# Cross-attention on eight cores: the row maxima are transposed before they are negated and split

## The chip, the cores and the metric

One Trainium2 chip, all eight of its cores, one program on each. A core has five engines that run their own queues and meet by semaphores: TensorE (PE, with its weight loads shown apart as PEld), VectorE (DVE), ScalarE (ACT), GpSimd (POOL) and SyncE (SP, which issues transfers here). The time of a run is the device time of the slowest core, in microseconds.

## The reference, cut to what matters

Grouped-query cross-attention with a residual and a layer norm: 4 batches, 1024 query rows and 1024 keys each, 8 key/value groups of 4 heads, head size 32.

```python
q = hidden_state @ Wq + bq
k = encoder_hidden_state @ Wk + bk
v = encoder_hidden_state @ Wv + bv
...
scores = jnp.einsum('bkgld,bksd->bkgls', q, k) * scale
scores = scores + encoder_attention_mask[:, :, None, :, :]
attn = jax.nn.softmax(scores, axis=-1)
out = jnp.einsum('bkgls,bksd->bkgld', attn, v)
out = out.transpose(0, 3, 1, 2, 4).reshape(b, l, H)
out = out @ Wo + bo
x = out + hidden_state
mu = jnp.mean(x, axis=-1, keepdims=True)
var = jnp.var(x, axis=-1, keepdims=True)
return (x - mu) * jax.lax.rsqrt(var + EPS) * gamma + beta
```

The softmax needs the maximum of each row of scores before it exponentiates: that maximum is what the change is about. The mask of this input is zero.

## The kernel before, in words

A core takes 512 query rows of one batch and all of its 1024 keys. First come the projections of keys, queries and values, each as three products of high and low parts. Then a loop of eight rounds (x = 0 to 7, one for each group of four heads) of eight steps (s = 0 to 7, one for each tile of 128 keys), in which everything is interleaved by hand.

**Two score passes.** `score_q` (L415) makes scores with queries on the partitions, into the banks `sc_q`; VectorE adds the mask and takes each row's maximum in one instruction (L816, `junk<-sc_q,mask_q`). A round has 16 such rows of tiles (4 tiles of queries by 4 heads), and `ROWS_AT` spreads them so that they run about a round ahead. `score_k` (L469) makes the scores again with keys on the partitions, into `sc_k`. Its contraction has 98 rows: 96 of high and low parts, and two in which the negated maximum stands as a high and a low part. So the exponential (ACT, L675) reads scores from which the maximum is already taken off. `times_v` (L480) multiplies by the values into the left half of the bank pair `out_misc`; the right half, `misc`, is shared by several things below.

**How a maximum gets there.** `split_max` (VectorE, L825 and L827) negates the 16 columns and makes the low part, after row 15 of the next round, in step 4. `turn_max` (PE, L422) transposes high and low parts into `misc` in step 6. `read_max` (ACT, L657) copies 32 rows out, and `max_ready` is raised. `store_max` (SP, L312) sends two transfers into `q_stack`, and the next round's first `score_k` waits for them (`nm_loaded`).

**What else meets these steps.** `q_terms` (PE, L381) projects queries for a later round into `misc`, a quarter at a time in steps 6, 7, 0 and 1; its first quarter waits until `misc` is free of the maxima:

```python
if part == 0:
    pe.wait_ge(wq_lo_done, m + 1)
    if m >= 2:
        pe.wait_ge(max_ready, m - 1)
```

The sums of the exponentials (`sum_keys`, L494) go to `misc` in step 5; VectorE's `invert` (L836 to L840, `sums_t`) reads them and `sums_read` lets `turn_max` write. `split_wq` (VectorE, L773, `wq_lo`) stands in step 4 behind `split_max`. `scale_out` (VectorE, L846, `o_n`) stands in step 6, in front of that step's two row maxima. POOL adds tiles of `probs` (L747), 128x1024 at a time, with hardly a pause.

The order on each engine is the program's order: there is no scheduler.

## Time and profile before

| | |
|---|---|
| median of three runs | 410.27 us (405.71 to 411.19) |
| the profiled execution: its time | 408.34 us |
| its span, slowest core (core 3) | 406.6 us |
| spans of the eight cores | 396.8 to 406.6 us |
| PE busy | 371.2 us (91%) |
| DVE busy | 306.6 us (75%) |
| POOL busy | 228.7 us (56%) |
| ACT busy | 196.3 us (48%) |

Busy is the share of the span in which an engine ran an instruction; a matmul's end is modelled, so a PE that is busy is not a PE at its peak. The page is that of the slowest core, but all eight have a trace, and the rows below are from core 1 and core 3. In a row of a timeline the first number is the start, the second the duration; "x2" means two instructions merged, and the bracket at the end says how long the engine was idle before it and what ended that.

### The profile page before, as it was taken

What the parts mean: (1) busy time and instruction counts of PE and PEld (TensorE: products, weight loads), DVE (VectorE), ACT (ScalarE), POOL (GpSimd) and SP (SyncE); (2) the same over time, 40 slices, a digit from 0 to 9 for tenths busy, and PEclk for the clock granted to TensorE, in tenths of its full rate; (3) what the DMA queues carried; (4) which work ended last, traced back from release to release, by engine and by line L of the source; (5) the groups of instructions that cost most, each with busy time, mean ns of one, the idle gap of its engine ahead of it and who ended that gap; (6) DMA issues with size and microseconds to landing.
All of it is one profiled execution on the core that took longest, in us unless ns stands there. A gap on an engine that the chain in (4) does not pass through costs nothing.

```text
span 406.6 us, 5090 instructions; the slowest of 8 cores (396.8 to 406.6 us)
## 1 busy us (share of the span) xinstructions
PE 371.2 (91%) x1826; PEld 226.8 (56%) x1826; DVE 306.6 (75%) x440; ACT 196.3 (48%) x356; POOL 228.7 (56%) x93
## 2 busy tenths in 40 slices
PE   2999969979999989999999999999799799999992
PEld 1887859965546536644553563464244233377881
DVE  2676448946878896889888887888797855994984
ACT  4666501024666554573666466456276576622000
POOL 0000600000699999499799969979957929980000
PEclk9988999989999997999999999999899889999998
DMA  7999996900230230041014004004078050000121
GB/s 191 285 307 308 293 246 163 241 6 3 85 99 0 70 80 36 2 129 55 1 58 126 0 1 131 2 2 129 0 245 327 1 210 0 2 0 2 52 103 52
DMA packets 17709, 41.06 MB, mean 101 GB/s; under 512 B 2448, under 2 KB 3984, under 8 KB 17424
## 3 DMA queue, kind: packets, MB, share of 16 engines
q1 hardware_dynamic: 17680, 40.71, 33.4%
q8 instruction: 14, 0.23, 0.2%
q14 instruction: 15, 0.12, 0.1%
HBM read 31.79 MB, written 8.39 MB: 99 GB/s over the span
## 4 chain that ended last, share of the span: by engine, by line
PE 55%; DMA 17%; DVE 16%; SPq 5%; issue 5%; ACT 1%; DVEq 0%
PE sc_k L469 13%; PE out_misc L480 11%; PE sc_q L415 11%; PE out_misc L381 7%; DMA q_scratch<-q_out_lo 5%; DMA ctx_raw<-ctxT 4%; DVE junk L816 4%; PE sc_q L561 3%; PE out_misc L561 3%; PE sc_k L561 3%; DMA wq_raw<-wq 3%; DMA k_scratch<-k_out_lo 3%; DMA q_stack<-q_scratch 2%; PE out_misc L494 2%; DVE o_n L846 2%
## 5 line engine op out<-in xcount | busy, mean ns | idle before, releaser
L747 POOL TENSOR_TENSOR probs<-probs 128x1024 f32<-128x1024 f32 x84 | 209.3, 2512 | 94.5 <-PE out_misc L480 74.8
L816 DVE CUSTOM_DVE_ANT_0 junk<-sc_q,mask_q 128x1024 bf16<-128x1024 f32 x128 | 152.8, 1220 | 44.9 <-PE sc_q L415 35.5
L675 ACT ACTIVATE probs<-sc_k 128x512 f32<-128x512 f32 x236 | 128.3, 596 | 93.9 <-PE sc_k L469 93.4
L469 PE MATMUL sc_k<-q_stack,k_stack 98*128 98x512 f32 x236 | 87.6, 445 | 2.9 <-ACT probs L675 2.9
L415 PE MATMUL sc_q<-k_stack,q_stack 96*128 96x512 f32 x256 | 77.6, 407 | 8.6 <-DVE row_max L816 7.4
L469 PEld LDWEIGHTS sc_k<-q_stack,k_stack 98*128 98x128 f32 x236 | 39.9, 191 | 76.4 <-ACT probs L675 63.1
L480 PE MATMUL out_misc<-probs,v_sb 128*32 128x512 f32 x512 | 70.9, 626 | 0.1
L415 PEld LDWEIGHTS sc_q<-k_stack,q_stack 96*128 96x128 f32 x256 | 47.3, 193 | 23.3 <-DVE row_max L816 11.8
L740 POOL MEMSET k_stack<- 2x8192 f32 x1 | 6.9, 6937 | 41.0 <-DVE wv_lo L801 41.0
L859 DVE TENSOR_TENSOR probs<-probs 128x1024 f32<-128x1024 f32 x14 | 19.0, 1393 | 3.6 <-PE out_misc L480 3.6
L396 PE MATMUL sc_q<-ctx_hi,wk_hi 128*128 128x512 f32 x32 | 14.5, 453 | 7.8 <-ACT ctx_hi L625 7.8
L480 PEld LDWEIGHTS out_misc<-probs,v_sb 128*32 128x32 f32 x512 | 10.3, 110 | 20.1 <-issue 18.8
L602 ACT ACTIVATE wq_hi<-wq_raw 128x1024 fp32r<-128x1024 f32 x8 | 8.5, 1059 | 26.8 <-DMA wq_raw<-wq 26.7
L381 PE MATMUL out_misc<-x_hi,wq_hi 128*128 128x512 f32 x48 | 19.6, 408 | 0.0
L381 PE MATMUL out_misc<-x_hi,wq_lo 128*128 128x512 f32 x48 | 19.5, 407 | 0.0
L381 PE MATMUL out_misc<-x_lo,wq_hi 128*128 128x512 f32 x48 | 19.3, 403 | 0.0
L734 ACT ACTIVATE std<-mv,eps 128x1 f32<-128x1 f32 x4 | 1.2, 296 | 31.2 <-DVE mv L964 31.2
L795 DVE TENSOR_TENSOR ctx_lo<-ctx_raw,ctx_hi 128x512 fp32r<-128x512 f32 x16 | 10.9, 692 | 6.6 <-ACT ctx_hi L625 6.4
L846 DVE TENSOR_TENSOR o_n<-o_raw,sums_t 128x512 f32<-128x512 f32 x8 | 15.2, 1894 | 0.1
L561 PE MATMUL sc_q<-over_probs,k_stack 128*128 128x512 f32 x60 | 14.1, 391 | 0.3 <-DVE over_probs L875 0.3
L396 PE MATMUL sc_q<-ctx_hi,wk_lo 128*128 128x512 f32 x32 | 14.3, 448 | 0.0
L836 DVE STREAM_TRANSPOSE sums_t<-out_misc 128x512 f32<-128x512 f32 x8 | 5.7, 711 | 10.6 <-PE out_misc L494 10.6
(105 smaller groups left out, 492.3 us busy)
## 6 DMA issues: line engine op xcount, KB each, us to landing
q_stack<-q_scratch SPq DMA_DIRECT2D x24, 256.0 KB, 4.1
ctx_raw<-ctxT SPq DMA_DIRECT2D x16, 256.0 KB, 9.3
wq_raw<-wq SPq DMA_DIRECT2D x8, 512.0 KB, 5.2
wo_raw<-wo SPq DMA_DIRECT2D x8, 512.0 KB, 8.4
x_raw<-xT SPq DMA_DIRECT2D x4, 512.0 KB, 10.1
mask_q<-mask SPq DMA_DIRECT2D x4, 512.0 KB, 8.7
q_scratch<-q_out_hi SPq DMA_DIRECT2D x8, 256.0 KB, 2.1
q_scratch<-q_out_lo SPq DMA_DIRECT2D x8, 256.0 KB, 2.5
```

The lines of the kernel that those rows point to most:

```text
L381: last = nc.tensor.matmul(q_bank(m), (wq_hi, wq_lo)[w][wq_slot(m)][:, k], a[:, k], start=n == 0, stop=n == len(terms) - 1)
L396: nc.tensor.matmul(bank[2 * m + f], w[:, k, m * P:(m + 1) * P], ctx_hi[:, k, keys], start=k == 0 and n == 0, stop=False)
L415: last = nc.tensor.matmul(sc_q[r % 2][:, f * CH:(f + 1) * CH], q_stack[x % 3][0:R3, h, t * P:(t + 1) * P], k_stack[0:R3, x, f * CH:(f + 1) ...
L469: nc.tensor.matmul(k_bank(x, s, h), k_stack[0:R, x, s * P:(s + 1) * P], q_stack[x % 3][0:R, h], start=True, stop=True).then_inc(k_scored, 1)
L480: last = nc.tensor.matmul(out_ps[h * D:(h + 1) * D], v_sb[:, s, x * D:(x + 1) * D], probs[:, s, h], start=s == 0, stop=s == ST - 1, tile_p ...
L561: last = nc.tensor.matmul(tiles[t][:, cols], o_split[:, g, a, rows], (wo_first, wo_second)[w][g][:, cols], start=g == 0 and i == 0, stop=g ...
L675: nc.scalar.activation(probs[:, s, h], k_bank(x, s, h), ACT.Exp).then_inc(exp_done, 1)
L747: nc.gpsimd.tensor_tensor(flat(to)[:, cols], flat(tile)[:, cols], flat(to)[:, cols], ALU.add).then_inc(key_added, 1)
L795: nc.vector.tensor_tensor(ctx_lo[:, k, keys], ctx_raw[:, r, keys], f32(ctx_hi[:, k, keys]), ALU.subtract).then_inc(kv_lo_done, 1)
L816: nc.vector.tensor_tensor_reduce(out=junk[r % 2][:], in0=sc_q[r % 2][:], in1=mask_q[:, t], scale=1.0, scalar=LOWEST, op0=ALU.add, op1=ALU.max,
L846: nc.vector.tensor_tensor(o_n[:], o_raw[:], sums_t[:], ALU.mult).then_inc(o_ready, 1)
L859: nc.vector.tensor_tensor(flat(ST - 1)[:, cols], flat(ST - 2)[:, cols], flat(ST - 1)[:, cols], ALU.add).then_inc(pair_added, 1)
```

## The change: where the negation and the split are done

`split_max` is gone. The raw maxima, in one of two sets of 16 columns of `row_max`, are transposed with the columns beside them (80 in all, so that the set of odd rounds comes out at partition 64). ScalarE then copies 16 rows out with the factor -1 as the high part and raises the new `max_high`. VectorE's new `low_max` waits for that, reads the same 16 rows out of PSUM and writes the low part; only now is `max_ready` raised. The transfers then take the two parts from `neg_max_t`.

```diff
+MAX_WIDE = 64 + ROWS
...
-        neg_max = tiny("neg_max", [P, P // ROWS, ROWS], F32R)
-        neg_max_t = tiny("neg_max_t", [2 * ROWS, P], F32)
-        row_max = tiny("row_max", [P, 2, ROWS], F32)
+        neg_max_t = tiny("neg_max_t", [MAX_WIDE, 2, P], F32R)
+        row_max = tiny("row_max", [P, ROWS + MAX_WIDE], F32)
...
+        def max_rows(x):
+
+            return slice(0, ROWS) if x % 2 == 0 else slice(MAX_WIDE - ROWS, MAX_WIDE)
...
-                                 neg_max_t[part * ROWS:(part + 1) * ROWS]).then_inc(nm_loaded[x % 3], 16)
+                                 f32(neg_max_t[max_rows(x), part])).then_inc(nm_loaded[x % 3], 16)
...
             def turn_max(x, to):
 
-                pe.wait_ge(max_split, x + 1)
-                nc.tensor.transpose(to[:, 0:P], f32(neg_max[:]).rearrange("p a c -> p (a c)"), ident[:]).then_inc(max_turned, 1)
+                pe.wait_ge(q_maxed, ROWS * (x + 1))
+                start = x % 2 * ROWS
+                nc.tensor.transpose(to[0:MAX_WIDE, 0:P], row_max[:, start:start + MAX_WIDE], ident[:]).then_inc(max_turned, 1)
...
             def read_max(x):
                 act.wait_ge(max_turned, x + 1)
-                if x > 0:
-                    act.wait_ge(nm_loaded[(x - 1) % 3], ring(x - 1, 3, 32))
-                nc.scalar.activation(neg_max_t[:], misc[0:2 * ROWS, 0:P], ACT.Copy).then_inc(max_ready, 1)
+                if x > 1:
+                    act.wait_ge(nm_loaded[(x - 2) % 3], ring(x - 2, 3, 32))
+                nc.scalar.activation(neg_max_t[max_rows(x), 0], misc[max_rows(x), 0:P], ACT.Copy, scale=-1.0).then_inc(max_high, 1)
...
+                at = x % 2 * MAX_WIDE + h * TT + t
...
+                if x >= 2 and r == 0:
+                    dve.wait_ge(max_turned, x - 1)
...
-                if r == ROWS - 1:
-                    split_max(x)
-
-            def split_max(x):
-                dve.wait_ge(q_maxed, ROWS * (x + 1))
-                wait(dve, max_turned, x)
-                nc.vector.tensor_scalar(neg_max[:, 0], row_max[:, x % 2], -1.0, None, ALU.mult).then_inc(max_chain, 1)
-                dve.wait_ge(max_chain, x + 1)
-                nc.vector.scalar_tensor_tensor(neg_max[:, 1], row_max[:, x % 2], -1.0, f32(neg_max[:, 0]), ALU.mult,
-                                               ALU.subtract).then_inc(max_split, 1)
+            def low_max(x):
+
+                dve.wait_ge(max_high, x + 1)
+                nc.vector.scalar_tensor_tensor(neg_max_t[max_rows(x), 1], misc[max_rows(x), 0:P], -1.0, f32(neg_max_t[max_rows(x), 0]),
+                                               ALU.mult, ALU.subtract).then_inc(max_ready, 1)
...
+            low_max(0)
             dve.wait_ge(mask_met, 1)
...
+                        if s == TURN_AT and x < LAST:
+                            low_max(x + 1)
                         for ahead_x, r in ahead(x, s):
                             maximum(ahead_x, r)
```

VectorE's queue in steps 4 to 6 of a round (from round 1 on), before; `junk` is the row maximum, `row_max` its result:

```order
L816 ISA junk_76,row_max<-sc_q,mask_q 128x1024 [waits q_scored]
L816 ISA row_max 128x1
L825 TENSOR_SCALAR neg_max<-row_max 128x16 [waits max_turned,q_maxed]
L827 SCALAR_TENSOR_TENSOR neg_max<-row_max,neg_max 128x16 [waits max_chain]
L773 TENSOR_TENSOR wq_lo_84<-wq_raw,wq_hi_82 128x1024 [waits wq_hi_done]
L836 STREAM_TRANSPOSE sums_t<-out_misc 128x512 [waits sums_done]
...
L846 TENSOR_TENSOR o_n<-o_raw,sums_t 128x512 [waits raw_out,norm]
L816 ISA junk_75,row_max<-sc_q,mask_q 128x1024 [waits q_scored]
```

The same place now:

```order
L826 ISA junk_76,row_max<-sc_q,mask_q 128x1024 [waits q_scored]
L826 ISA row_max 128x1
L778 TENSOR_TENSOR wq_lo_84<-wq_raw,wq_hi_82 128x1024 [waits wq_hi_done]
L842 STREAM_TRANSPOSE sums_t<-out_misc 128x512 [waits sums_done]
...
L852 TENSOR_TENSOR o_n<-o_raw,sums_t 128x512 [waits raw_out,norm]
L833 SCALAR_TENSOR_TENSOR neg_max_t<-out_misc,neg_max_t 16x128 [waits max_high]
L826 ISA junk_75,row_max<-sc_q,mask_q 128x1024 [waits q_scored]
```

Two instructions left step 4, in front of `wq_lo`; one came into step 6, behind `o_n` and in front of the row maxima.

PE's queue in step 6 now (L427 is the transpose, L419 `score_q`, L385 the first quarter of `q_terms`):

```order
L427 MATMUL out_misc<-ident,row_max 80x128 [waits q_maxed,sums_read,q_out2]
L485 MATMUL out_misc<-probs,v_sb 32x512 [waits exp_done]
L485 MATMUL out_misc<-probs,v_sb 32x512 x3
L474 MATMUL sc_k<-q_stack_61,k_stack 128x512 [waits exp_done] x2
L419 MATMUL sc_q<-k_stack,q_stack_60 128x512 [waits q_maxed]
L419 MATMUL sc_q<-k_stack,q_stack_60 128x512
L385 MATMUL out_misc<-x_hi,wq_hi_82 128x512 [waits max_ready,wq_lo_done]
```

PE's order is what it was; the transpose no longer waits for `max_split`, and the wait of L385 for `max_ready` is now a wait for VectorE, where it was one for ScalarE.

## Rows read from the trace of the kernel before

**Rows 1.** Cores: time from first to last instruction, mean granted TensorE clock.

```profile
core 1: 402.9 us, clock 0.963
core 3: 406.6 us, clock 0.955
```

**Rows 2.** Timeline of core 1, DVE, round 2, steps 4 to 6: start, duration, instruction.

```profile
181.81 1.29 DVE L825 TENSOR_SCALAR neg_max<-row_max 128x16 fp32r<-128x16 f32 x1
183.14 0.18 DVE L827 SCALAR_TENSOR_TENSOR neg_max<-row_max,neg_max 128x16 fp32r<-128x16 f32 x1
183.23 1.22 DVE L773 TENSOR_TENSOR wq_lo<-wq_raw,wq_hi 128x1024 fp32r<-128x1024 f32 x1
184.98 0.72 DVE L836 STREAM_TRANSPOSE sums_t<-out_misc 128x512 f32<-128x512 f32 x1 [0.53 <-PE out_misc L494]
...
187.77 1.22 DVE L816 CUSTOM_DVE_ANT_0 junk<-sc_q,mask_q 128x1024 bf16<-128x1024 f32 x1
...
188.92 0.69 DVE L846 TENSOR_TENSOR o_n<-o_raw,sums_t 128x512 f32<-128x512 f32 x1
```

**Rows 3.** Timeline of core 1, PE, the same place, and the transpose a round earlier.

```profile
152.35 0.30 PE L422 MATMUL out_misc<-ident,neg_max 128*128 128x128 f32 x1 [0.22 <-issue]
...
185.80 0.30 PE L422 MATMUL out_misc<-ident,neg_max 128*128 128x128 f32 x1 [0.22 <-issue]
...
187.91 0.74 PE L415 MATMUL sc_q<-k_stack,q_stack 96*128 96x512 f32 x2 [0.15 <-DVE row_max L816]
188.49 0.40 PE L381 MATMUL out_misc<-x_hi,wq_hi 128*128 128x512 f32 x1
```

**Rows 4.** Timeline of core 1, ACT, the same place.

```profile
186.43 0.26 ACT L657 ACTIVATE neg_max_t<-out_misc 32x128 f32<-32x128 f32 x1
```

**Rows 5.** Timeline of core 1, POOL, the same place.

```profile
183.22 5.81 POOL L747 TENSOR_TENSOR probs<-probs 128x1024 f32<-128x1024 f32 x2
189.17 2.69 POOL L747 TENSOR_TENSOR probs<-probs 128x1024 f32<-128x1024 f32 x1
```

**Rows 6.** Timeline of core 3, DVE, POOL and PE, rounds 1 and 2.

```profile
147.20 2.37 POOL L747 TENSOR_TENSOR probs<-probs 128x1024 f32<-128x1024 f32 x1
147.22 3.43 DVE L773 TENSOR_TENSOR wq_lo<-wq_raw,wq_hi 128x1024 fp32r<-128x1024 f32 x1
151.39 0.44 PE L422 MATMUL out_misc<-ident,neg_max 128*128 128x128 f32 x1 [1.81 <-issue]
186.73 0.30 PE L422 MATMUL out_misc<-ident,neg_max 128*128 128x128 f32 x1 [0.22 <-issue]
189.79 2.38 POOL L747 TENSOR_TENSOR probs<-probs 128x1024 f32<-128x1024 f32 x1
189.85 2.87 DVE L846 TENSOR_TENSOR o_n<-o_raw,sums_t 128x512 f32<-128x512 f32 x1
```

**Rows 7.** Windows: length, each engine's busy time, then PEclk; core 1, then core 3.

```profile
320.80:324.20 3.40, 3.40 (x12) 1.22 (x10) 2.67 (x3) 2.25 (x5) 3.40 (x2) 0.50 0.13 34
151.20:158.00 6.80, 6.61 (x19) 3.86 (x20) 5.86 (x10) 1.99 (x4) 6.66 (x3) 0.50 0.25 81
```

**Rows 8.** Timeline of core 1, DVE and PE, round 6, steps 5 and 6.

```profile
315.70 1.26 DVE L825 TENSOR_SCALAR neg_max<-row_max 128x16 fp32r<-128x16 f32 x1
317.00 2.28 DVE L827 SCALAR_TENSOR_TENSOR neg_max<-row_max,neg_max 128x16 fp32r<-128x16 f32 x1
320.00 0.30 PE L422 MATMUL out_misc<-ident,neg_max 128*128 128x128 f32 x1 [1.69 <-DVE sums_t L836]
```

**Rows 9.** Timeline of core 1, PE and DVE, the last score row ahead of the rounds.

```profile
91.44 0.63 PE L381 MATMUL out_misc<-x_hi,wq_hi 128*128 128x512 f32 x1
91.83 1.22 DVE L816 CUSTOM_DVE_ANT_0 junk<-sc_q,mask_q 128x1024 bf16<-128x1024 f32 x1 [0.58 <-PE sc_q L415]
```

**Rows 10.** DVE groups by line and shape, core 3: count, busy us, mean ns, idle before.

```profile
L825 DVE TENSOR_SCALAR neg_max<-row_max 128x16 fp32r<-128x16 f32 x8 | 7.6, 954 | 0.3
L827 DVE SCALAR_TENSOR_TENSOR neg_max<-row_max,neg_max 128x16 fp32r<-128x16 f32 x8 | 3.5, 438 | 0.3
L791 DVE SCALAR_TENSOR_TENSOR wk_lo<-wk_raw,wk_hi 128x256 fp32r<-128x256 f32 x8 | 3.4, 421 | 3.0 <-ACT wk_hi L621 3.0
L894 DVE TENSOR_TENSOR v_sb<-sc_k,bv_r 128x256 f32<-128x256 f32 x4 | 1.7, 422 | 5.3 <-PE sc_k L437 5.3
```

More of the change, by code:

```diff
@@ L215, in cross_attention @@
         q_scored, q_maxed, seen = sem("q_scored"), sem("q_maxed"), sem("seen")
-        max_chain, max_split, max_turned, max_ready = sem("max_chain"), sem("max_split"), sem("max_turned"), sem("max_ready")
+        max_turned, max_high, max_ready = sem("max_turned"), sem("max_high"), sem("max_ready")
         k_scored, k_masked, exp_done, pv_done = sem("k_scored"), sem("k_masked"), sem("exp_done"), sem("pv_done")
@@ L769, in _ @@
             nc.vector.memset(eps[:], EPS)
-            nc.vector.memset(f32(neg_max[:, 2:]), 0.0).then_inc(consts_set, 1)
+            nc.vector.memset(row_max[:], 0.0).then_inc(consts_set, 1)
             def split_wq(m):
@@ L810, in maximum @@
                 t, h = divmod(r, HEADS)
+                at = x % 2 * MAX_WIDE + h * TT + t
                 if x == 0 and h == 0:
                     dve.wait_ge(mask_in[t], 16)
+                if (x, r) == (0, 0):
+                    dve.wait_ge(consts_set, 1)
                 if (x, r) == (0, 1):
                     dve.wait_ge(k_stored[0], 32)
+                if x >= 2 and r == 0:
+                    dve.wait_ge(max_turned, x - 1)
                 wait_before(dve, q_scored, ROWS * x + r + 1, seen)
@@ L817, in maximum @@
                                                op0=ALU.add, op1=ALU.max,
-                                               accum_out=row_max[:, x % 2, h * TT + t:h * TT + t + 1]).then_inc(q_maxed, 1)
-                if r == ROWS - 1:
-                    split_max(x)
-            def split_max(x):
-                dve.wait_ge(q_maxed, ROWS * (x + 1))
-                wait(dve, max_turned, x)
-                nc.vector.tensor_scalar(neg_max[:, 0], row_max[:, x % 2], -1.0, None, ALU.mult).then_inc(max_chain, 1)
-                dve.wait_ge(max_chain, x + 1)
-                nc.vector.scalar_tensor_tensor(neg_max[:, 1], row_max[:, x % 2], -1.0, f32(neg_max[:, 0]), ALU.mult,
-                                               ALU.subtract).then_inc(max_split, 1)
+                                               accum_out=row_max[:, at:at + 1]).then_inc(q_maxed, 1)
+            def low_max(x):
+                dve.wait_ge(max_high, x + 1)
+                nc.vector.scalar_tensor_tensor(neg_max_t[max_rows(x), 1], misc[max_rows(x), 0:P], -1.0, f32(neg_max_t[max_rows(x), 0]),
+                                               ALU.mult, ALU.subtract).then_inc(max_ready, 1)
             def invert(x):
```

## The prediction

> **What bounds the kernel now.** I read the cores first. The slowest is core 3, with a span of 406.6 us; core 1 has 402.9 us [rows 1]. The profiled execution took 408.34 us, so 1.7 us lie outside its span, and it stands 1.9 us under the median of 410.27 us. Then I read the timelines of PE and VectorE around the transpose, since PE is busy 91% of the span and a change of this kind can only matter where PE waits. On core 1 PE runs through steps 5 and 6 of round 2 with two holes of 0.22 and 0.15 us [rows 3]: PE is the bound, VectorE follows close behind, and a wait put on PE in the rounds has little to hide behind.
>
> Why is core 3 slower? Its round from transpose to transpose takes 186.73 - 151.39 = 35.34 us [rows 6], on core 1 185.80 - 152.35 = 33.45 us [rows 3]. In round 1 its `wq_lo` came 0.02 us after a POOL addition had begun and took 3.43 us instead of 1.22 [rows 2, 6]; the transpose, which waits for VectorE's `invert` behind it, found PE idle for 1.81 us, and from 151.2 us on PE stood at half its clock, 1.2 GHz, for 6.8 us [rows 6, 7].
>
> **What is removed.** Two VectorE instructions of 16 columns, eight times. They are tiny, but cost 954 and 438 ns on average [rows 10], because they read and write SBUF while POOL does: on core 1 the first takes 1.29 us and ends at 183.10, just before POOL's next addition starts at 183.22 [rows 2, 5]. That is some 1.4 us a round of VectorE's time, and three places decide what it is worth.
>
> In rounds 0 to 4 `wq_lo` stands behind them. It has two SBUF inputs and will meet the same POOL addition, so it takes over the wait. Without the two it starts when POOL ends, near 183.1 instead of 183.23, and ends 0.15 to 0.3 us earlier. Behind it `sums_t` waits 0.53 us for PE [rows 2], so PE gains nothing there. What can go is core 3's accident, since `wq_lo` now waits for the end of POOL's addition from the front instead of arriving after the next one began. I therefore start the sum from core 1, 402.9 us.
>
> In round 5 there is no `wq_lo`, and I cost the removal at nothing: its sums come from PE, as above.
>
> In round 6 the two cost 1.26 and 2.28 us, from 315.70 on, and `invert` stands behind them: PE's transpose starts at 320.00 after 1.69 us of idleness, released by `sums_t`, and from 320.8 us PE stands at 1.2 GHz for 3.4 us [rows 7, 8]. Without them VectorE starts `invert` 3.5 us earlier and the transpose finds its way free. The gain lies between the idle time, 1.7 us, and that plus half of 3.4 us, 3.4 us; ScalarE's exponentials are close behind PE there, so I take the middle, **-2.6 us**.
>
> **What is added, and who waits for it.** `low_max` reads one tile from PSUM and one from SBUF, 16 by 128. Its price lies between the 0.18 us that the 16-column form takes undisturbed [rows 2] and the 422 ns of `v_sb`, 256 columns from PSUM [rows 10]; I take 0.3 us with the handover. ScalarE's copy is one of 128 columns before and after, 0.26 us [rows 4].
>
> `v_sb` out of PSUM takes 422 ns and `wk_lo` out of SBUF 421 for the same 256 columns [rows 10], so I add nothing for PSUM. The Trainium skill (Perfetto Trace Analysis, Optimizing Scalar/DVE Operations) speaks against the move: it gives VectorE about 125 ns of fixed overhead on PSUM and about 60 on SBUF. By it, an estimate, each of the five `low_max` that PE waits for would be 0.07 us dearer and the sum 0.3 us higher.
>
> The price is not the matter; the place is. `max_ready` is now raised by VectorE, behind `o_n`, and PE's `q_terms` waits for it. In round 2 on core 1 the copy ends at 186.69 [rows 4], so before the change `q_terms` went at 188.49 without any wait [rows 3]. Now it must wait until VectorE has finished the second row maximum (from 187.77 on), `o_n` and `low_max` [rows 2]. What queues behind PE's wait: the second score row of step 6, the `score_k` of step 7, and so VectorE's next maximum and ScalarE's exponentials. SP's two transfers go out later too, but the next round's scores are over ten us away.
>
> Price of that wait, rounds 1 to 4. **Short end**: `o_n` takes 0.69 us, so `low_max` is done at 188.92 + 0.69 + 0.3 = 189.91, 1.42 us after 188.49. **Long end**: `o_n` takes 2.87 us, as on core 3, where it started 0.06 us after a POOL addition [rows 6]: 188.92 + 2.87 + 0.3 - 188.49 = 3.6 us. Which? On core 1 POOL's next addition starts at 189.17, only 0.25 us behind `o_n` at 188.92 [rows 2, 5]. Since `wq_lo` ends 0.15 to 0.3 us earlier, so does the addition that it holds up, and POOL's next start moves to 188.87 to 189.02. That is a tie. I take half of the rounds at each end: 2 x 1.42 + 2 x 3.6 = **+10.0 us**. After a long wait the clock should fall, as after core 3's idle 1.81 us: 6.8 us at 1.2 GHz made its round 35.34 - 33.45 = 1.9 us longer, so 0.95 us for 3.4 us; twice, **+1.9 us**. Round 0 has no `o_n`, and rounds 5 and 6 have no `q_terms` in step 6: nothing.
>
> Ahead of the rounds it is the same. `q_terms` of the third projection started at 91.44; now it waits for the row maximum that ends at 93.05 and for `low_max(0)`: 93.35, 1.9 us later [rows 9]. It ran partly at half clock then (a matmul of 0.63 us against 0.40 [rows 3, 9]), so a part may come back: **+1.7 us**.
>
> Sum for the slowest core: 402.9 + 1.7 + 10.0 + 1.9 - 2.6 = 413.9 us, and with 1.7 us outside the span **415.6 us**, 1.3% over the median.
>
> **Rivals.** *All waits short* (0.20): `o_n` keeps its place before POOL and 1.4 us of idleness leaves the clock up, as nothing shorter than 1.69 us in these rows was followed by the low clock. 402.9 + 1.7 + 4 x 1.42 - 2.6 + 1.7 = 409.4 us, no change.
>
> *All waits long, the slower side* (0.28): the place is step 6 of rounds 1 to 4, the mechanism that POOL's addition starts before `o_n`, the point from which it decides a shift of POOL by 0.25 us, of which 0.15 to 0.3 are expected. Each round pays 3.6 us and a low clock of 0.95 to 1.9 us: 402.9 + 1.7 + 4 x (4.55 to 5.5) - 2.6 + 1.7 = 421.9 to 425.7 us. For it speaks that core 3 lost the place by 0.06 us and paid in full; against it, that a longer round gives POOL time to fall into another phase. The Trainium skill (SBUF — State Buffer, Who interferes with whom) says that whichever of the two engines issues first holds the shared ports for the whole instruction. The trace agrees, with 2.87 us [rows 6].
>
> *The wait is hidden* (0.05): VectorE, 1.4 us a round lighter, would be through `o_n` before PE asks. Then 402.9 - 2.6 + 1.7 = 402.0 us, 2.0% faster. Against it: VectorE waits for PE's sums in step 5, so it cannot start step 6 earlier.
>
> *The change doesn't do what it says* (0.02): the order shows that it does; only a later `invert` for another reason in round 6 would leave that gain out, and the time near 418 us.
>
> The forecast, a mixture of short and long waits, has 0.45. The range is **407 to 422 us**: from under the short rival to the near end of the long one. A measurement of this kernel cannot tell much less than 2% from no change, so the bounds are 402 and 418.5 us. Faster: the hidden case, 0.04. Slower: most of the long case (0.24) and a seventh of the mixture, 0.31. Within 2%: 0.65.
>
> **What would show it.** In the profile after, `TENSOR_SCALAR` on `neg_max` is gone and `wq_lo` is the instruction that ends with POOL's addition. PE's first `q_terms` matmul of step 6 in rounds 1 to 4 has an idle time in front of it, released by VectorE's `neg_max_t`, of 1.2 to 3.5 us, and one of 1.5 to 2 us ahead of the rounds. In `o_n`, 0.7 or 2.8 us tells short from long. In round 6 `sums_t` starts near 315.7 plus the shift of the rounds before, and the transpose has no 1.7 us in front. I am wrong if `q_terms` goes without waiting, if `o_n` stays at 0.7 us and the time still rises, or if round 6 keeps its hole.

## The result, and the profile after

The changed kernel takes 426.08 us (median of four runs, 424.61 to 426.99), the kernel before 408.23 us beside it: a ratio of 1.043, 95% interval 1.034 to 1.053. It is slower, and lies above the range. On another chip the two gave 1.045 [1.034, 1.056]. In some executions the cores of one die, or of both, were granted a lower clock; the ratios leave those out, and of the first four and the last two experiments too few were left for an interval.

```profile
core 1: 416.8 us, clock 0.956
core 3: 422.8 us, clock 0.954
```

Against [rows 1] both grew, by 14 and 16 us. From the starts of the eight transposes on each core's timeline the span splits into stretches. The means over the eight cores of the two profiled executions, in us:

| stretch | before | after | difference | forecast |
|---|---|---|---|---|
| to the first transpose | 80.2 | 82.2 | +2.0 | 0 |
| to the second (lead-in) | 35.2 | 38.4 | +3.2 | +1.7 |
| to the third | 33.8 | 33.1 | -0.6 | 0 |
| to the fourth, fifth, sixth, seventh | 33.7, 33.5, 33.9, 36.9 | 38.0, 37.7, 39.6, 39.5 | +4.4, +4.2, +5.7, +2.6 | +11.9 in all |
| to the eighth (round 6) | 30.8 | 28.8 | -2.0 | -2.6 |
| to the end | 83.0 | 82.6 | -0.3 | 0 |

The line that holds step 6 of rounds 1 to 4 is where the time went: 16.8 us, from the unrounded means. The first of the page's groups below has grown an idle column, "13.9 <-DVE neg_max_t"; `wq_lo` is longer on the mean (1843 ns; 2.1 to 2.5 us in the rounds, where it was 1.2 on core 1), the two instructions on `neg_max` [rows 10] are gone; `low_max`, from the groups by shape of core 1, takes 281 ns.

```profile
L385 PE MATMUL out_misc<-x_hi,wq_hi 128*128 128x512 f32 x48 | 21.1, 441 | 13.9 <-DVE neg_max_t L833 13.9
...
L852 DVE TENSOR_TENSOR o_n<-o_raw,sums_t 128x512 f32<-128x512 f32 x8 | 17.2, 2154 | 0.1
...
L778 DVE TENSOR_TENSOR wq_lo<-wq_raw,wq_hi 128x1024 fp32r<-128x1024 f32 x8 | 14.7, 1843 | 2.4 <-ACT wq_hi L607 2.4
```

```profile
L833 DVE SCALAR_TENSOR_TENSOR neg_max_t<-out_misc,neg_max_t 16x128 fp32r<-16x128 f32 x8 | 2.2, 281 | 0.1
```

Step 6 of round 2 on core 1, first PE, then VectorE, POOL and ScalarE: start, duration, instruction, and in brackets the idle time in front.

```profile
191.66 0.73 PE L419 MATMUL sc_q<-k_stack,q_stack 96*128 96x512 f32 x2 [0.17 <-DVE row_max L826]
195.67 0.47 PE L385 MATMUL out_misc<-x_hi,wq_hi 128*128 128x512 f32 x1 [3.28 <-DVE neg_max_t L833]
```

```profile
192.67 2.53 DVE L852 TENSOR_TENSOR o_n<-o_raw,sums_t 128x512 f32<-128x512 f32 x1
195.23 0.29 DVE L833 SCALAR_TENSOR_TENSOR neg_max_t<-out_misc,neg_max_t 16x128 fp32r<-16x128 f32 x1
```

```profile
192.31 2.34 POOL L752 TENSOR_TENSOR probs<-probs 128x1024 f32<-128x1024 f32 x1
194.61 2.83 POOL L752 TENSOR_TENSOR probs<-probs 128x1024 f32<-128x1024 f32 x1
```

```profile
190.32 0.27 ACT L662 ACTIVATE neg_max_t<-out_misc 16x128 fp32r<-16x128 f32 x1
...
195.23 0.63 ACT L691 ACTIVATE k_stack<-o_n 128x512 fp32r<-128x512 f32 x1 [2.86 <-DVE o_n L852]
```

Read them in order of time. ScalarE has the high part at 190.59. POOL's addition starts at 192.31, `o_n` 0.36 us behind it, and `o_n` takes 2.53 us. Only then comes `low_max`, done at 195.52, and PE, which had nothing else to do, goes on at 195.67 after 3.28 us. In [rows 3] it went on at once. Right behind it the clock is 1.2 GHz for 3.4 us (window of core 1: length, busy times, PEclk, DMA share and GB/s):

```profile
196.10:199.50 3.40, 3.40 (x10) 2.37 (x8) 0.97 (x3) 0.00 (x0) 3.26 (x2) 0.50 0.05 10
```

That is no single case. PE's idle time in front of `q_terms`, all eight cores: 3.2 to 3.5 us in round 1, 3.0 to 3.3 in round 2, 2.8 to 3.2 in round 3, 1.4 to 2.3 in round 4. With 30 of these 32 waits comes a stretch at 1.2 GHz of 3.4 or 6.8 us, mean 3.9; in the kernel before there is one at the 32 places. In 14 of the 30 it begins behind the wait, in 16 inside it, up to 2.3 us before its end. Ahead of the rounds it is the same; core 1's row is typical of all eight:

```profile
88.05 0.77 PE L385 MATMUL out_misc<-x_hi,wq_hi 128*128 128x512 f32 x1 [1.76 <-DVE neg_max_t L833]
```

PE's waits of core 1 (us in total, times, longest) name two more that the kernel before had not, or had smaller:

```profile
PE out_misc L385 <- DVE neg_max_t L833: 13.3, 5, 3.5
...
PE sc_q L419 <- DMA q_stack<-q_scratch: 1.4, 1, 1.4
...
PE sc_k L474 <- DMA q_stack<-neg_max_t: 0.8, 1, 0.8
```

The last belongs to round 6. Its hole is closed: the transpose goes at 334.99 with no idle time in front, where [rows 8] had 1.69 us. But the transfers of round 7's maxima wait for `low_max`, that stands behind `o_n` here too. They are issued at 336.99, 2.0 us after the transpose; before it was 0.6 us. PE's first `score_k` of round 7 then waits 0.8 to 2.1 us on the eight cores; here core 1, then core 3:

```profile
339.61 0.73 PE L474 MATMUL sc_k<-q_stack,k_stack 98*128 98x512 f32 x2 [0.77 <-DMA q_stack<-neg_max_t]
```

```profile
344.22 0.74 PE L474 MATMUL sc_k<-q_stack,k_stack 98*128 98x512 f32 x2 [2.12 <-DMA q_stack<-neg_max_t]
```

The middle one stands in the round to the sixth transpose, the one that grew most. `stack_q` waits until `store_q` has landed. On core 1 that store took 4.5 us (issues: name, count, KB, us to landing, of 252 to 262 us), and a packet of instructions moved in the same stretch:

```profile
q8 instruction: 1, 0.02, 0.6%
...
q_scratch<-q_out_lo SPq DMA_DIRECT2D x1, 256.0 KB, 4.5
```

On all eight cores after the change this store takes 3.9 to 4.8 us, and PE waits 0.7 to 1.7 us for `stack_q`, 1.3 on the mean; the store took 2.4 to 2.9 us before on seven cores and 3.8 on core 3. The packet came 1.2 to 2.1 us behind the issue after the change; before, 2.0 to 2.4, and 1.3 on core 3.

### The profile page after: what moved, and what is told of

Same layout as the page of the kernel before. It is cut to its first block, busy times and chain, and to the rows that moved or that the text cites. A ratio compares the mean times of both kernels' runs of the same rounds, so it can differ in the third digit from the quotient of the medians.

```text
span 422.8 us, 5075 instructions; the slowest of 8 cores (416.8 to 422.8 us)
## 1 busy us (share of the span) xinstructions
PE 375.3 (89%) x1826; PEld 228.5 (54%) x1826; DVE 302.1 (71%) x432; ACT 196.8 (47%) x356; POOL 227.1 (54%) x93
## 4 chain that ended last, share of the span: by engine, by line
PE 57%; DVE 17%; DMA 15%; SPq 5%; issue 4%; ACT 1%; DVEq 0%
PE sc_k L474 13%; PE sc_q L419 12%; PE out_misc L485 11%; PE out_misc L385 9%; DMA ctx_raw<-ctxT 4%; DVE junk L826 4%; DMA q_scratch<-q_out_lo 4%; DVE o_n L852 3%; PE sc_q L566 3%; PE out_misc L566 3%; PE sc_k L566 3%; DMA wq_raw<-wq 2%; PE out_misc L499 2%; DMA k_scratch<-k_out_lo 2%; SPq L273 2%
## 5 line engine op out<-in xcount | busy, mean ns | idle before, releaser
L419 PE MATMUL sc_q<-k_stack,q_stack 96*128 96x512 f32 x256 | 80.1, 418 | 8.1 <-DVE row_max L826 6.5
L485 PE MATMUL out_misc<-probs,v_sb 128*32 128x512 f32 x512 | 69.4, 614 | 0.1
L419 PEld LDWEIGHTS sc_q<-k_stack,q_stack 96*128 96x128 f32 x256 | 49.1, 200 | 23.5 <-DVE row_max L826 11.2
L385 PE MATMUL out_misc<-x_hi,wq_hi 128*128 128x512 f32 x48 | 21.1, 441 | 13.9 <-DVE neg_max_t L833 13.9
L385 PE MATMUL out_misc<-x_lo,wq_hi 128*128 128x512 f32 x48 | 21.1, 440 | 0.0
L385 PE MATMUL out_misc<-x_hi,wq_lo 128*128 128x512 f32 x48 | 20.8, 434 | 0.0
L385 PEld LDWEIGHTS out_misc<-x_hi,wq_hi 128*128 128x128 f32 x48 | 10.1, 209 | 18.7 <-issue 16.6
L852 DVE TENSOR_TENSOR o_n<-o_raw,sums_t 128x512 f32<-128x512 f32 x8 | 17.2, 2154 | 0.1
L778 DVE TENSOR_TENSOR wq_lo<-wq_raw,wq_hi 128x1024 fp32r<-128x1024 f32 x8 | 14.7, 1843 | 2.4 <-ACT wq_hi L607 2.4
```

Of the source, the lines that this page charges most:

```text
L385: last = nc.tensor.matmul(q_bank(m), (wq_hi, wq_lo)[w][wq_slot(m)][:, k], a[:, k], start=n == 0, stop=n == len(terms) - 1)
L419: last = nc.tensor.matmul(sc_q[r % 2][:, f * CH:(f + 1) * CH], q_stack[x % 3][0:R3, h, t * P:(t + 1) * P], k_stack[0:R3, x, f * CH:(f + 1) ...
L485: last = nc.tensor.matmul(out_ps[h * D:(h + 1) * D], v_sb[:, s, x * D:(x + 1) * D], probs[:, s, h], start=s == 0, stop=s == ST - 1, tile_p ...
L778: nc.vector.tensor_tensor(wq_lo[wq_slot(m)][:], wq_raw[:], f32(wq_hi[wq_slot(m)][:]), ALU.subtract).then_inc(wq_lo_done, 1)
L852: nc.vector.tensor_tensor(o_n[:], o_raw[:], sums_t[:], ALU.mult).then_inc(o_ready, 1)
```

## Experiments

The runs are numbered as they ran (e1 to e18). Their theories: *Order*: PE loses its time because `max_ready`, which frees `misc`, is raised behind `o_n`. *Load*: `o_n` and `wq_lo` run long against POOL, so VectorE is late in step 6 and PE would lose the time at its score rows, whatever frees `misc`. A third question is the *phase*: why `o_n` was long everywhere.

**Both kernels again**, unchanged.

> The changed kernel once more, to stand beside the others of this study on the same chip and clock. Order theory: the same four waits in front of q_terms and 1.8 us ahead of the rounds, 4% over the kernel before beside it. Theory that the first result hung on the chip or the moment: within 2% of it.

> The kernel before once more, for its trace beside the others on this chip. Order theory: no idle time over 0.3 us in front of q_terms. If wq_lo loses its place to POOL (3.4 us) in round 1, as it did on core 3 of the first profile, the transpose behind it waits 1.8 to 2.2 us.

1.045 [1.034, 1.056], and 1.000 [0.996, 1.004] for the kernel before against itself. The latter's trace adds one thing: on cores 3 and 5 `o_n` takes 2.9 us in rounds 2 and 3, as long as after the change, and PE's `q_terms` goes without a wait; such a round takes 34.06 us where the others take 33.45. A long `o_n` was there before, at 0.6 us a round, because no `q_terms` waited for it.

**The wait alone.** To the kernel before:

```diff
                     if m >= 2:
                         pe.wait_ge(max_ready, m - 1)
+                    if m > Q_FIRST:
+                        pe.wait_ge(o_ready, m - Q_FIRST)
```

> The kernel before, with one wait added: the first q_terms matmul of step 6 waits for o_n of the same step. VectorE's work and order are those of before. Order theory: 1.1 us of idleness in front of q_terms where o_n takes 0.7 us (188.92 + 0.69 - 188.49), 3.3 where it takes 2.9. With the first in all four rounds 408 + 4.5 = 412.5 us; with the second and the low clock behind it 408 + 4 x 4.3 to 5.2 = 425 to 429 us. Since VectorE keeps its two instructions in step 4, round 1 should be short on core 1. Load theory: o_n is no later than before, a wait for it costs little: 408 to 410 us.

> The kernel before with PE's wait for o_n added, again, beside the kernel before at another clock. In its first run the waits were 0.2 to 0.5, 3.2, 3.2 and 2.1 to 2.3 us in rounds 1 to 4, after a wq_lo of 3.4 us, and it stood 2.9% over. Order theory: waits of 1.1 us in rounds in which o_n takes 0.7 us, 3.2 where it takes 2.8; 1 to 3% over. Load theory: within 1%.

432.1 us against 419.96 the first time; 1.034 [1.029, 1.040] the second. No work of VectorE was changed, and most of the loss is there: order, not load. Core 0 of the second run, rounds 1 and 2, VectorE, POOL and PE:

```profile
155.32 0.69 DVE L848 TENSOR_TENSOR o_n<-o_raw,sums_t 128x512 f32<-128x512 f32 x1
...
189.37 2.83 DVE L848 TENSOR_TENSOR o_n<-o_raw,sums_t 128x512 f32<-128x512 f32 x1
```

```profile
155.53 2.74 POOL L749 TENSOR_TENSOR probs<-probs 128x1024 f32<-128x1024 f32 x1
...
189.32 2.34 POOL L749 TENSOR_TENSOR probs<-probs 128x1024 f32<-128x1024 f32 x1
```

```profile
156.16 0.47 PE L383 MATMUL out_misc<-x_hi,wq_hi 128*128 128x512 f32 x1 [1.11 <-DVE o_n L848]
...
192.35 0.76 PE L383 MATMUL out_misc<-x_hi,wq_hi 128*128 128x512 f32 x1 [3.25 <-DVE o_n L848]
```

In round 1 `o_n` starts 0.21 us ahead of POOL, and PE waits 1.11 us. One round later it starts 0.05 us behind and PE waits 3.25. So it is on all eight cores: seven short waits (and one of 1.86) in round 1, eight of 3.24 to 3.27 in round 2. In this kernel nothing was taken off VectorE, so a short wait is enough to move POOL's additions against `o_n`.

**The phase.** The changed kernel, with the two removed instructions back in front of `wq_lo`, on a dead tile:

```diff
+                if r == ROWS - 1:
...
+                    nc.vector.tensor_scalar(dead[:], row_max[:, start:start + ROWS], -1.0, None, ALU.mult).then_inc(max_chain, 1)
...
+                    nc.vector.scalar_tensor_tensor(dead[:], row_max[:, start:start + ROWS], -1.0, f32(dead[:]), ALU.mult,
+                                                   ALU.subtract).then_inc(max_chain, 1)
```

> The changed kernel, with two dead instructions of 16 columns put back on VectorE in front of wq_lo, in the form of the two that were removed; nothing reads their result. Phase theory (o_n lost its place because wq_lo and with it POOL's addition moved up by 0.3 us): in round 1 of core 1 o_n starts 0.25 us ahead of POOL again, takes 0.7 us, and PE waits 1.4 us there; if that holds through round 4, 408 + 1.8 + 4 x 1.4 = about 415.5 us, with the hole of round 6 back. Rival (the longer rounds themselves put POOL out of phase): o_n takes 2.5 us or more from round 2 on and the time is 424 to 428 us.

> The changed kernel with the two dead instructions again, beside the kernel before at another clock. Phase theory: where wq_lo takes 1.2 us and o_n starts ahead of POOL, o_n takes 0.7 us and PE waits 1.4 us; 1 to 2% over the kernel before. Rival (one of the two, wq_lo or o_n, meets POOL's addition whatever stands in front, and any wait moves POOL on): 4 to 5% over, as the first time.

438.34 against 419.96 us, and 1.048 [1.042, 1.055]: no faster than without them. In the second run the waits of round 1 are 1.3 to 3.5 us; in round 3 they are 3.1 to 3.5 on every core. In rounds 1 to 3, where `wq_lo` took 3.4 us `o_n` took 1.4, and where `wq_lo` took 1.2 `o_n` took 2.5 to 2.9, on core 2 in round 1 alone 0.7: but for that one, one of the two meets the addition. With PE's waits in place, the put-back does not bring the short `o_n` back.

That does not clear the removal. The ninth kernel, below, keeps the removal and has no wait in front of `q_terms`, neither in the rounds nor ahead of them; there `o_n` takes 2.1 to 2.7 us on all eight cores in rounds 1 to 3. Core 1, round 1, VectorE and PE, then POOL:

```profile
145.24 2.42 DVE L778 TENSOR_TENSOR wq_lo<-wq_raw,wq_hi 128x1024 fp32r<-128x1024 f32 x1
...
149.34 0.28 PE L427 MATMUL out_misc<-ident,row_max 128*80 128x128 f32 x1 [0.22 <-issue]
...
152.66 2.65 DVE L852 TENSOR_TENSOR o_n<-o_raw,sums_t 128x512 f32<-128x512 f32 x1
```

```profile
152.37 2.38 POOL L752 TENSOR_TENSOR probs<-probs 128x1024 f32<-128x1024 f32 x1
```

Here `wq_lo` ends 1.68 us ahead of the transpose and POOL's addition starts 3.03 us behind it; in [rows 2, 3, 5] it was 1.35 and 3.37. In the changed kernel, round 1, the addition starts 2.80 to 3.10 us behind the transpose, and `o_n` 3.12, its place in the kernel before. In the ninth the addition starts 3.02 to 3.07 us behind it; `o_n` stands 0.2 us later there, behind the moved `low_max`, but at 3.12 it would have been too late as well. In all these rounds the addition starts 4.7 us behind the end of `wq_lo`. So the removal alone, by ending `wq_lo` some 0.3 us earlier, puts the addition in front of `o_n`; and the added wait of run 11 does the same a round later (`wq_lo` ends 1.65 us ahead of the transpose in round 2, 1.36 to 1.39 in round 1 on the seven cores with short waits). Each is enough by itself.

**Without POOL's additions.** POOL adds 64 of the 1024 columns of each piece, so the sums of the exponentials are incomplete:

```diff
-                cols = slice(i * HEADS * CH // ADD_PIECES, (i + 1) * HEADS * CH // ADD_PIECES)
+                cols = slice(i * HEADS * CH // ADD_PIECES, i * HEADS * CH // ADD_PIECES + 64)
```

> The changed kernel in which POOL adds only the first 64 of the 1024 columns of each piece, so the sums of the exponentials are incomplete and POOL is in nobody's way. If POOL's addition makes the long waits: o_n takes 0.7 us everywhere, PE waits 1.1 to 1.4 us in rounds 1 to 4 and 1.8 us ahead of the rounds, the clock falls after none of the four, and the kernel stands 1.8 to 7.5 us (0.5 to 1.9%) over the next one. If the wait for VectorE costs the same with no POOL beside it: 4% over the next one.

> The kernel before with the same small POOL additions (the sums incomplete). o_n 0.7 us and wq_lo 1.2 us everywhere, the negation and split in front of invert 0.3 us in round 6, so no hole of 1.6 us there: 0 to 1% under the kernel before. It is the measure for the run ahead of it.

413.54 and 398.22 us, 15.3 us (3.8%) apart: well over what I expected of short waits. All waits were short, 1.29 to 1.43 us in all four rounds and on all cores. By stretches (means over cores) the lead-in lost 3.6 us, the four rounds 2.5, 1.9, 2.0 and 2.6, and the part behind round 6's transpose 1.5. Two rounds with the same wait show why they cost more than they last. PE of core 0 in round 1, and its window; then core 1, which waited 1.29 us there too:

```profile
158.60 0.47 PE L385 MATMUL out_misc<-x_hi,wq_hi 128*128 128x512 f32 x1 [1.29 <-DVE neg_max_t L833]
```

```profile
159.60:163.00 3.40, 3.40 (x11) 1.81 (x13) 1.23 (x2) 0.98 (x2) 0.00 (x0) 0.50 0.02 5
```

```profile
156.50:159.90 3.40, 3.40 (x19) 1.87 (x18) 1.24 (x4) 1.45 (x3) 0.00 (x0) 1.00 0.02 5
```

PEclk is 0.50 in the one and 1.00 in the other, PE got through 11 matmuls and 19. The round took 35.78 us on core 0 and 34.21 on core 1; without the wait it is 32.73. So a wait of 1.3 us costs 1.5, and the low clock, where it follows, another 1.6. It followed 12 of these 32 waits.

That short waits alone do this was still to be shown, with no wait and the same low part on VectorE. The twelfth kernel, below, has both; `o_n` of rounds 0 to 4 stands a step later in it:

> The twelfth kernel (no wait for low_max ahead of q_terms) with POOL adding only the first 64 columns of each piece, so its sums are incomplete. If PE's short waits and the clock behind them are the 15.3 us between the thirteenth and fourteenth kernel: 398.2 us and 0.7 for the transfers ahead of round 7, 398 to 400 us, 0.98 of the kernel before. If low_max, its PSUM read or ScalarE's new place cost something by themselves: well over 400, toward 413 us.

404.13 us; in two of its executions the mean of the eight spans is 394.2 us, against 393.4 for the fourteenth kernel and 407.1 for the thirteenth. Without the wait 0.8 of 13.7 us are left. `low_max`, its PSUM read and ScalarE's factor cost next to nothing by themselves.

**Where low_max stands.** First ahead of `o_n` in step 6 (run 8):

```diff
+                        if s == TURN_AT and x < LAST:
+                            low_max(x + 1)
                         if s == SCALE_AT[x] and x > 0:
                             scale_out(x - 1)
```

> The changed kernel with low_max and o_n of step 6 in the other order, low_max first. Order theory: PE waits only for the second row maximum of step 5 and 0.3 us of low_max, 188.92 + 0.3 - 188.49 = 0.75 us a round instead of 1.4 to 3.5, so 4 x 0.75 = 3 us, with 1.8 us ahead of the rounds and -2.4 us of round 6: about 2.5 us over the kernel before, within 1%. o_n starts 0.3 us later and takes 2.5 us or more. Load theory: those long o_n cost as much as they do in the changed kernel, 3 to 4% over the kernel before.

Then between the first two row maxima of step 5 (run 1); there, and ahead of the rounds before the last `v_sb` (run 7); and that in rounds 0 to 4 only (run 9, with `and x < LAST - 2`):

```diff
+                        for i, (ahead_x, r) in enumerate(ahead(x, s)):
+                            if s == TURN_AT - 1 and i == 1:
+                                low_max(x + 1)
+                            maximum(ahead_x, r)
...
                 rows("v", t, 1)
+                if t == ST - 1:
+                    low_max(0)
```

> The changed kernel, with low_max moved from behind o_n in step 6 to between the two row maxima of step 5. Order theory (PE loses its time because max_ready is raised behind o_n): low_max ends 0.3 us behind the first row maximum of step 5, before PE asks, so no idle time stands in front of the first q_terms matmul of step 6 in rounds 1 to 4; the wait of 1.8 us ahead of the rounds stays, the gain of 2.4 us in round 6 stays: 408 + 1.8 - 2.4 = about 407 us (404 to 410). Load theory (VectorE is late in step 6 whatever releases misc, since o_n takes 2.5 us and more against POOL's addition): o_n still takes 2.5 us or more and PE waits for row maxima instead: 420 to 426 us.

> low_max between the row maxima of step 5, and ahead of the rounds low_max(0) put ahead of the last two VectorE steps instead of behind the last row maximum but one. Order theory: the 1.8 us of idleness in front of q_terms ahead of the rounds goes too, so 1.8 us under the first experiment: from the kernel before, -2.4 us of round 6 and at most 1 us of other changes, 0.5 to 1% faster. Load theory: as slow as the changed kernel, 3 to 4% over the kernel before.

> The seventh kernel (low_max between the row maxima of step 5 and early ahead of the rounds), but in rounds 5 and 6, where no q_terms stands in step 6, low_max goes back behind o_n. In round 5 of the seventh run low_max, which waits for the transpose, held up two row maxima of step 5, and the round 6 behind it took 30.2 to 31.0 us, as long as in the kernel before (30.3 to 31.2), against 28.3 in the changed kernel. If that is where the gain of round 6 went, round 6 falls to 28.3 to 29 us, and the kernel stands 1.5 to 2 us (0.4 to 0.5%) under the kernel before. If not, it is the same as the seventh, 1.000.

Ahead of `o_n` (run 8): 1.006 [1.002, 1.010], with waits of 0.69 to 0.83 us, and a long `o_n` that `q_terms` no longer waits for. Between the row maxima (run 1): 416.55 us against 419.96; with the early one (run 7) 1.000 [0.996, 1.004], and no wait left in front of `q_terms`. Swapping two instructions took back 13.7 of 18.0 us (by the mean of the eight spans): order, once more. And behind none of the 32 waits of the eighth run stands a low clock; its stretches to the fourth and fifth transposes take 34.1 and 33.9 us, those of the seventh run, without a wait, 34.0 and 33.9. A wait of 0.8 us cost nothing there, since without it PE waits 0.6 to 1.1 us for the exponentials a little later (run 7).

I had expected 0.5 to 1% of gain of the seventh run. Its round 6 took 30.6 us on the mean, not 28.8. In round 5 VectorE reached `low_max` long before the transpose, and two row maxima stood behind it:

```profile
293.47 0.28 DVE L833 SCALAR_TENSOR_TENSOR neg_max_t<-out_misc,neg_max_t 16x128 fp32r<-16x128 f32 x1 [3.08 <-ACT neg_max_t L662]
```

The ninth kernel mends that, and its round 6 takes 28.8 us. Its time, 1.010 [1.004, 1.016] from two executions, does not follow: one core, at 409.8 us, set it in the profiled one; the mean of the eight spans (402.0 us against 400.8) is nearer to no difference. I leave it open.

**The load theory's own case.** ScalarE copies both, VectorE subtracts in SBUF, PE waits for ScalarE alone:

```diff
+                nc.scalar.activation(f32(neg_max_t[max_rows(x), 1]), misc[max_rows(x), 0:P], ACT.Copy, scale=-1.0).then_inc(max_high, 1)
...
-                        pe.wait_ge(max_ready, m - 1)
+                        pe.wait_ge(max_high, 2 * (m - 1))
...
+                nc.vector.tensor_tensor(neg_max_t[max_rows(x), 1], f32(neg_max_t[max_rows(x), 1]), f32(neg_max_t[max_rows(x), 0]),
+                                        ALU.subtract).then_inc(max_ready, 1)
```

> The changed kernel, but ScalarE copies the negated maxima out of PSUM twice (high part and full value), PE's users of misc wait for ScalarE alone, and VectorE's low_max subtracts in SBUF at the place where the changed kernel has it, behind o_n. Order theory: no idle time in front of q_terms, in the rounds or ahead of them; low_max may take up to 2.9 us against POOL, but only SP waits for it: 408 - 2.4 = about 405.5 us (402 to 409). Load theory: VectorE has as much or more to do in step 6 and the time stays at 420 to 428 us.

427.53 against 419.96 us, though no `q_terms` waits. Here load was right. VectorE, POOL, ScalarE and PE of core 3, round 2:

```profile
195.39 2.59 DVE L853 TENSOR_TENSOR o_n<-o_raw,sums_t 128x512 f32<-128x512 f32 x1
198.01 2.34 DVE L834 TENSOR_TENSOR neg_max_t<-neg_max_t 16x128 fp32r<-16x128 f32 x1
```

```profile
197.39 2.81 POOL L753 TENSOR_TENSOR probs<-probs 128x1024 f32<-128x1024 f32 x1
```

```profile
198.01 0.63 ACT L692 ACTIVATE k_stack<-o_n 128x512 fp32r<-128x512 f32 x1 [2.92 <-DVE o_n L853]
```

```profile
199.18 0.99 PE L474 MATMUL sc_k<-q_stack,k_stack 98*128 98x512 f32 x2 [0.76 <-ACT probs L681]
201.67 0.72 PE L419 MATMUL sc_q<-k_stack,q_stack 96*128 96x512 f32 x2 [1.50 <-DVE row_max L827]
```

The subtraction of 16 rows, now with both operands in SBUF, takes 2.34 us against POOL's addition, behind an `o_n` that just took 2.59; ahead of the rounds the same instruction takes 0.28. PE waits 1.5 us for the row maximum behind both. With one operand in PSUM it took 0.29 us, in the middle of a POOL addition (195.23 in the rows of the result). The Trainium skill (SBUF — State Buffer, Who interferes with whom) says that an instruction of VectorE with two SBUF inputs contends with one of GpSimd that reads SBUF, and one with at most one such input, outside the two-port modes, does not. The two rows agree.

**Where o_n stands.** The other wait of 0.76 us in these rows, for the exponentials, is in the kernels with an `o_n` of 2 us or more in step 6 whose `q_terms` does not wait (0.6 to 1.1 us in runs 1, 7 and 9): ScalarE's copy of `o_n` stands in its queue ahead of them. So the ninth kernel with `o_n` one step later, and the kernel before with the same:

```diff
-NORM_AT, SCALE_AT, SPLIT_AT = [5] * 7 + [3], [6] * 7 + [4], [7] * 7 + [5]
+NORM_AT, SCALE_AT, SPLIT_AT = [5] * 7 + [3], [7] * 5 + [6, 6] + [4], [7] * 7 + [5]
```

> The ninth kernel with scale_out (o_n) of rounds 0 to 4 moved from step 6 to step 7, ahead of that step's row maxima. If the long o_n in step 6 costs PE anything there (the idle 0.7 us ahead of score_k that the profile puts down to the exponentials, 0.4 to 0.6 us a round), 1 to 2 us under the ninth; if VectorE only meets POOL a step later, the same; if step 7's three row maxima come late by it, 2 us or more over the ninth.

> The kernel before with o_n of rounds 0 to 4 in step 7. ScalarE's copy of o_n moves with it, and no longer stands in front of step 6's exponentials while o_n is held up. If the twelfth kernel's gain is that alone: as fast as the next run, 0.5 to 1% under the kernel before. If the change (round 6 without its hole) has a part in it: about 1.6 us (0.4%) slower than the next run.

> The twelfth kernel again (low_max between the row maxima of step 5, early ahead of the rounds, o_n in step 7), beside the run ahead of it. It was 0.74% faster than the kernel before, between 0.1 and 1.4%. If that holds: 0.990 to 0.996; if it was the draw of the runs: 1.000.

0.993 [0.986, 0.999] for the twelfth and 0.997 [0.994, 1.001] the second time, 1.006 [1.002, 1.010] for the kernel before with `o_n` moved. ScalarE and PE of core 5 in the ninth kernel, then ScalarE and PE of core 5 in the twelfth:

```profile
187.28 0.63 ACT L691 ACTIVATE k_stack<-o_n 128x512 fp32r<-128x512 f32 x1 [2.94 <-DVE o_n L852]
```

```profile
188.46 0.99 PE L474 MATMUL sc_k<-q_stack,k_stack 98*128 98x512 f32 x2 [0.76 <-ACT probs L680]
```

```profile
190.42 0.63 ACT L691 ACTIVATE k_stack<-o_n 128x512 fp32r<-128x512 f32 x1 [0.38 <-DVE o_n L852]
```

```profile
188.41 0.74 PE L474 MATMUL sc_k<-q_stack,k_stack 98*128 98x512 f32 x2
```

The wait is gone, and the stretches to the fourth and fifth transposes take 33.4 and 33.1 us (mean over cores, run 16) where the ninth kernel's take 34.1 and 33.8. `o_n` is still 2 us long; no queue stands behind it. The move alone gains nothing in the kernel before, so the change has its part: round 6 takes 29.0 us against 30.8 in run 15. The mean of the eight spans, 398.7 us against 400.5 for the kernel before, says 0.4%; by the time of the slowest core "no change" is not ruled out. This is the fastest version here.

**Round 7's transfers.** The twelfth kernel, with `low_max` of round 6 ahead of `o_n`:

```diff
+                        if s == TURN_AT and x == LAST - 1:
+                            low_max(x + 1)
                         if s == SCALE_AT[x] and x > 0:
                             scale_out(x - 1)
...
-                        if s == TURN_AT and LAST - 2 <= x < LAST:
+                        if s == TURN_AT and x == LAST - 2:
```

> The twelfth kernel with low_max of round 7's maxima ahead of o_n in round 6. There the transfers were issued 1.95 us behind the transpose, with PE idle for 0.8 us ahead of round 7's first score_k; in the kernel before they went 0.6 us behind it, with no idle time. If o_n in front is why: issued 1.3 to 1.5 us behind it and 0.2 to 0.5 us idle, a gain of at most 0.6 us, too small for the time to show. If ScalarE's copy is late instead: as before.

The transfers went 1.5 us behind the transpose, as expected, and PE did not gain: it waits 1.3 to 1.6 us, for something else (core 0, ScalarE and PE):

```profile
316.20 0.63 ACT L691 ACTIVATE k_stack<-o_n 128x512 fp32r<-128x512 f32 x1 [1.58 <-DVE o_n L852]
```

```profile
317.46 0.89 PE L474 MATMUL sc_k<-q_stack,k_stack 98*128 98x512 f32 x2 [1.27 <-ACT probs L680]
```

`o_n`, now last, holds up ScalarE's copy, and that the exponentials. 407.53 us, with no ratio.

## Why the prediction was wrong, point by point

**Right.** PE is the bound, and a wait put on it has little to hide behind. The price of `low_max` (0.3 us forecast, 0.27 to 0.29 measured), its cause (its place, not PSUM), the releaser that the profile would show, the end of `TENSOR_SCALAR` on `neg_max`, `wq_lo` taking over the wait for POOL, the length of the idle time ahead of the rounds (1.5 to 2 us forecast, 1.76). Round 6 lost its hole: -2.6 forecast, -2.0 measured. The 0.3 us that I worked out for PSUM from the Trainium skill (Perfetto Trace Analysis, Optimizing Scalar/DVE Operations) is less than any run here could show.

**Half of the rounds at each end.** This step failed. `o_n` was long (2.2 to 2.9 us) in rounds 1 to 3 on every core, with waits of 2.8 to 3.5 us, and short or middling in round 4 (0.7 to 1.6, waits of 1.4 to 2.3). I took its start against POOL for a tie to be drawn round by round. The mechanism was the one that I named, and it left nothing to draw: `wq_lo` ended 0.3 us earlier, the far end of my 0.15 to 0.3, and POOL's addition, 0.2 to 0.3 us behind `o_n` before on the cores but core 3, started 0.02 to 0.32 us ahead of it in round 1 and 0.3 to 0.7 in rounds 2 and 3. What I did not foresee is that a wait by itself does the same, so that putting the 0.3 us back was no remedy. Why a wait moves POOL's additions by just that much against PE I have not settled, nor what sets round 4.

The rival "all waits long" was the nearest, with 0.28; its range of 421.9 to 425.7 us ends 0.4 us under the result. That closeness is partly luck. It charged 18.2 to 22.0 us for the four rounds, which cost 16.8, and 1.3 of these on the mean belong to another wait (below); the start of the sum and the lead-in were too low by about as much.

**The low clock.** I charged 0.95 us in two rounds, from one comparison of core 3 with core 1. It came with 30 of 32 waits: the count was wrong more than the price. The stretches of rounds 1 and 2 grew by 4.4 and 4.2 us with waits of 3.4 and 3.2 on the mean, which leaves 1.0 us each for the clock and all else; where the stretch begins inside the wait, part of it meets no work. Where it begins behind the wait, the pair above prices 3.4 us of it at 1.6 us, near the half that 1.2 GHz takes of it. I also wrote that a wait of 1.4 us leaves the clock up, since no row showed otherwise; 12 of 32 such waits were followed by the low clock. So the short rival was priced too low as well: without POOL it was 15.3 us, not the 7.4 (4 x 1.42 + 1.7) of the sum.

**The start from core 1.** I began at 402.9 us because core 3's accident would go. It went: core 3's stretch to the third transpose takes 33.0 us, as on the other cores, where it took 34.9. But the cores stayed apart for another reason: cores 0 and 3 have the longest span after the change, 422.8 us against core 1's 416.8, and core 3 is 6.2 us behind core 1 at the first transpose already. The start with the 1.7 us makes 404.6, and the kernel before took 408.23 in the median: 3.6 of the 10.5 us that the forecast was short. Rounds 1 to 4 make up 4.9 of them, the lead-in 1.5 and round 6 0.6, by the means over cores; what is left nearly cancels.

**Ahead of the rounds.** +1.7 forecast, with a part to come back from the low clock. That stretch grew by 3.2 us: 1.76 us of wait, and 7.7 us at 1.2 GHz in it instead of 4.3, on the mean.

**Transfers costed at nothing.** "The next round's scores are over ten us away" holds for the rounds before the sixth. From round 6's transpose PE reaches round 7's first scores in 3.9 us, and it waited 0.8 to 2.1. The last stretch did not grow by it (-0.3 us).

**What I did not see.** In the round to the sixth transpose PE waits 1.4 us for `stack_q` on core 1. That the packet of instructions delays the store was a guess, and the traces speak against it: in run 16 the packet comes 2.1 to 2.4 us behind the issue on seven cores, as it did in the kernel before, and the store takes 4.2 to 4.8 us on all eight. What lengthens it stays open.

The sum of what the changed kernel costs in rounds 1 to 4 is then 16.8 us instead of 11.9. Without POOL's additions the same rounds cost 9.0 (2.5 + 1.9 + 2.0 + 2.6): by this comparison the wait and its clock are the larger part, POOL's collision the smaller.

## What to carry to other kernels

Before a step is moved to another engine, look at what stands in front of it in that engine's queue and which engine then waits behind it: here an instruction of 0.3 us cost 18 us in one place of the queue and nothing two places further up. Price a wait on a busy PE with its low clock, in every round in which it recurs, and do not take its length from the trace of before if a neighbour's phase sets it: both the instructions that go and the wait that comes shift the phase, here by 0.3 us each, and a margin of 0.25 us was gone on every core. When one wait is removed, read which queue's head is late next: PE waited behind `o_n` through VectorE, and with that gone through ScalarE.

## What the runs showed of the hardware

An addition of POOL on SBUF held a VectorE instruction of 16 by 128 with both operands in SBUF for 2.34 us, and one of the same shape with one operand in PSUM not at all (0.29 us). The low clock is no steady function of a wait's length in these runs: it followed none of 32 waits of 0.7 to 0.8 us (run 8), 12 of 32 of 1.3 to 1.4 (run 13), and came with all 24 of 2.8 to 3.5 in the changed kernel, and of two cores with the same wait of 1.29 us in the same round one had it and the other not.
